# A new timetable for the feed-forward work woven into a tower kernel: each tile's selection in a quarter round of its own

**Trace summary.** How to read it: one execution, slowest core, us unless ns; L and a number is a source line. 1 busy time by engine, 2 the same in 40 slices (tenths; PEclk the granted TensorE clock), 3 DMA queues, 4 the chain that set the end, 5 groups by cost and what they waited for, 6 DMA issues and landing times.

```text
span 6915.3 us, 135962 instructions
## 1 busy us (share of the span) xinstructions
PE 4916.3 (71%) x44522; PEld 3840.7 (56%) x44522; DVE 4543.7 (66%) x14790; ACT 3998.5 (58%) x9660; POOL 4080.6 (59%) x4100
## 2 busy tenths in 40 slices
PE   8887778767786877877787778867788677861111
PEld 7864667366663766456663666546664566721111
DVE  5556777577775767576775777667775767764441
ACT  5554566755675656745666556755667456662322
POOL 0002667656674677746675666745776566757775
PEclk9897877867787878867788778867788677885555
DMA  1000222111221122212221222211221112211111
GB/s 40 22 15 28 58 67 64 46 53 56 62 62 42 56 62 61 58 48 57 60 64 41 58 64 60 58 40 55 61 63 55 51 55 60 62 37 51 52 52 42
DMA packets 182081, 362.74 MB, mean 52 GB/s; under 512 B 88000, under 2 KB 90048, under 8 KB 181184
## 3 DMA queue, kind: packets, MB, share of 16 engines
q0 software_dynamic: 131072, 268.70, 14.1%
q1 hardware_dynamic: 50256, 84.79, 3.9%
HBM read 351.10 MB, written 2.10 MB: 51 GB/s over the span
## 4 chain that ended last, share of the span: by engine, by line
PE 33%; DVE 27%; issue 14%; POOL 14%; ACT 11%; DMA 1%; DVEq 1%; ACTq 0%; SPq 0%; POOLq 0%
POOL ffn L1084 14%; PE psum L437 4%; PE psum L312 3%; DVE dk L716 3%; PE psum L425 3%; DVE ffn L1241 3%; PE psum L344 3%; PE psum L296 2%; PE psum L283 2%; ACT ffn L1194 2%; PE psum L447 2%; PE psum L407 2%; PE psum L284 2%; DVE ffn L1344 2%; DVE ffn L1320 2%
## 5 line engine op out<-in xcount | busy, mean ns | idle before, releaser
L1084 POOL DMA_INDIRECT ffn<-in_kv,ffn x4096 | 4080.4, 996 | 2797.9 <-issue 1860.8
L1194 ACT ACTIVATE ffn<-ffn 128x128 f32<-128x128 f32 x4096 | 1300.0, 393 | 823.3 <-DMA ffn<-in_kv,ffn 819.5
L623 DVE TENSOR_REDUCE ssq<-sq 128x16 f32<-128x512 f32 x640 | 437.3, 683 | 467.9 <-ACT yz L497 405.9
L296 PE MATMUL psum<-cst,yz 128*128 128x128 f32 x2560 | 455.5, 306 | 404.0 <-ACT h L504 231.5
L296 PEld LDWEIGHTS psum<-cst,yz 128*128 128x128 f32 x2560 | 322.3, 156 | 694.7 <-issue 404.6
L283 PEld LDWEIGHTS psum<-wconv,h 128*128 128x128 f32 x4096 | 532.2, 201 | 238.4 <-ACT yz L497 165.8
L283 PE MATMUL psum<-wconv,h 128*128 128x128 f32 x4096 | 591.0, 290 | 77.6 <-ACT yz L497 75.0
L494 ACT ACTIVATE sq<-psum 128x512 f32<-128x512 f32 x640 | 379.2, 592 | 420.6 <-PE psum L284 243.0
L312 PE MATMUL psum<-cst,pl 128*128 128x96 f32 x4096 | 578.3, 290 | 1.0 <-DVE pl L662 0.9
L312 PEld LDWEIGHTS psum<-cst,pl 128*128 128x128 f32 x4096 | 549.1, 209 | 5.3 <-issue 3.3
L425 PE MATMUL psum<-xg,wm 32*64 32x32 f32 x18432 | 487.6, 277 | 82.8 <-DVE dk L716 47.4
(11 more groups left out here) (145 smaller groups left out, 8923.0 us busy)
## 6 DMA issues: line engine op xcount, KB each, us to landing
wm<-in_modes SPq DMA_DIRECT2D x192, 384.0 KB
ffn<-in_kv,ffn POOLq DMA_INDIRECT x4096
tower<-pl SPq DMA_DIRECT2D x512, 2.0 KB
h<-in_x SPq DMA_DIRECT2D x64, 48.0 KB
ffn<-in_consts SPq DMA_DIRECT2D x1, 1497.0 KB, 8.8
ffn<-tower SPq DMA_DIRECT2D x32, 32.0 KB
out<-ffn SPq DMA_DIRECT2D x32, 32.0 KB, 2.3
cst<-in_consts SPq DMA_DIRECT2D x1, 818.0 KB, 4.4
```

The lines of the kernel that those rows point to most:

```text
L296: last = nc.tensor.transpose(t_bank[:, j * P:(j + 1) * P], z[:, j * P:(j + 1) * P], ident)
L623: V.tensor_reduce(ssq[:, b * 64 + (i % 4) * 16:b * 64 + (i % 4 + 1) * 16], sq[:, (i % 2) * BANK:(i % 2 + 1) * BANK].rearrange("p (a c) -> ...
L1084: self.nc.gpsimd.indirect_dma_start(out=self.gb[:, at:at + 128], out_offset=None, in_=self.d["kv"], in_offset=bass.IndirectOffsetOnAxis(ap ...
L1194: last = A(row, row, ACT.Identity, scale=self.wt[:, n * TOPK + k:n * TOPK + k + 1])
```

**Starting point.**

- time, median of 3 runs: 6926.85 us (6919.14 to 6928.48)
- the profiled execution's own time: 6917.17 us
- span of its profile: 6915.3 us
- busy: TensorE (PE) / VectorE (DVE): 4916.3 us (71%) / 4543.7 us (66%)
- busy: ScalarE (ACT) / GpSimd (POOL): 3998.5 us (58%) / 4080.6 us (59%)
- mean granted TensorE clock: 0.765 of full speed
- gathers (GpSimd, indirect DMA): 4096, 996 ns each

**Reference program.**

```python
h = _L0_tok_ref(x, ...)                       # tower: 4 layers of FFT, mixing of modes, inverse FFT, norm
h = _layernorm(h + _L0_attn_ref(h, ...))      # per image, 64 tokens
h = _layernorm(h + _L0_ffn_ref(h, ...))
...
# _L0_ffn_ref, b = image, n = token
q = (x @ Wq).reshape(b, n, HEADS, DIM) * DIM ** (-0.5)
kv_scores, indices = _pk(x, Wq_pk, pk_keys)   # two top-16 of 64 keys, then the top 16 of their sums
ind = indices + offsets[None, None, :, None]
k = jnp.einsum('bnhk,bnhkd->bnhd', kv_scores, keys_table[ind])
v = jnp.einsum('bnhk,bnhkd->bnhd', kv_scores, values_table[ind])
sim = jnp.einsum('bihd,bjhd->bhij', q, k)     # causal, within the image
attn = jax.nn.softmax(jnp.where(causal, sim, neg), axis=-1)
out = jnp.einsum('bhij,bjhd->bhid', attn, v)  # then heads joined, @ Wo
```

**Patch.** Only the timetable is changed. A group's first tile had its selection in a stretch of its own, from 0.15 of a quarter before the round's end to 0.08 after it; the other tiles had theirs from 0.85 before to 0.08 after their quarter's start. Now every tile's selection runs from 0.04 to 0.88 of its quarter. The sums move from 0.13 and on to 0.97 and on, the second attention from 1.0 to 2.2 to 1.9 to 2.97. No instruction, buffer or wait is added or dropped; the engines' queues hold the same events in another order against the tower's.

```diff
-POST = [("h1Tq", 1.0), ("qT", 1.1), ("kT", 1.35), ("s0", 1.45), ("s1", 1.55), ("expa", 1.83), ("pT0", 1.87),
-        ("o0", 1.9), ("pT1", 1.93), ("o1", 1.96), ("oT", 2.0), ("res2", 2.05), ("ln2", 2.08), ("store", 2.2)]
+POST = [("h1Tq", 1.9), ("qT", 2.0), ("kT", 2.2), ("s0", 2.3), ("s1", 2.4), ("expa", 2.65), ("pT0", 2.69),
+        ("o0", 2.73), ("pT1", 2.77), ("o1", 2.81), ("oT", 2.85), ("res2", 2.88), ("ln2", 2.91), ("store", 2.97)]
...
 def tile_events(tile):
-    first = tile % TILES == 0
-    start, end = (-0.15, 0.08) if first else (-0.85, 0.08)
+    start, end = 0.04, 0.88
     events = [(start - 0.03, "hin")]
     events += [(start + (end - start) * n / len(PRE), kind) for n, kind in enumerate(PRE)]
-    events += [(0.02, "expw"), (0.06, "norm")] if first else [(-0.17, "expw"), (-0.12, "norm")]
+    events += [(0.65, "expw"), (0.69, "norm")]
     for u in range(HEADS):
         for p in range(PARTS):
-            events.append((0.13 + (u + (p + 1) / PARTS) / HEADS, "scale%d%d" % (u, p)))
-        events += [(0.15 + (u + 1) / HEADS, "fold%d" % u), (0.16 + (u + 1) / HEADS, "sum%d" % u)]
+            events.append((0.97 + (u + (p + 1) / PARTS) / HEADS, "scale%d%d" % (u, p)))
+        events += [(0.99 + (u + 1) / HEADS, "fold%d" % u), (1.0 + (u + 1) / HEADS, "sum%d" % u)]
     events += [(at, kind) for kind, at in POST]
     return [((tile + TILES) * UNIT + round(at * UNIT), kind, tile) for at, kind in events]
```

**After the run.** Run time went down by 1.2%.

The changed kernel takes 6840.21 us (median of 4 runs, 6833.91 to 6848.85) against 6924.7 us before (4 runs): a ratio of 0.9879, 95% interval 0.9862 to 0.9897, or 84 us less.

What follows compares the result with a forecast made beforehand. The tower's rounds of about 800 us, with the first tile's selection exposed, and a tail paced by gathers were taken as the bound. -175 + 80 - 30 = -125 us gave about 6800 us, 8 times in 10 between 6710 and 6930.

Steps and rivals of the forecast that it cites:

- The burst is exposed by about 60 us a round: At each gap between rounds, the selection of a group's first tile is the chain itself, exposing about 60 us a round.
- spread, it costs 30 to 35 us: Within a round, a spread selection costs perhaps 30 to 35 us, estimated by sharing 166 us of other work.
- gain 25 us a round: In each round, turning the first tile's exposed selection into a spread one gains about 25 us.
- 574 us for a round of the tower alone: In a round, the tower alone takes about 574 us: first gather near 634 us, less 60 us.
- Seven rounds gain 175 us: Over seven rounds, spreading the first tile's selection gains about 25 us each, 175 us in all.
- the second round is lighter by about 30 us: The second round carries a tile less of sums and more than one less of attention, about 30 us back.
- The tail grows by 80 us: After the tower, 112 more gathers are left: 624 x 1.25 = 780 us in place of 700 us, a loss of 80 us.
- The other side: Spread selection stalls the tower's queues as before, above all in the last stage; rounds 800 us, about 6980 us; slower 0.18.

**Why the prediction was nearly right, and which step missed.**

The main cause of the measured 84 us: the first tile's selection is no longer pressed into 0.23 of a quarter of a round, but spread over 0.84 of one. With that one burst put back and all else of the change kept, the kernel took 6998.68 us against 6840.21 us; so the spreading gave 158 us, of which the rest of the change (later sums and attention, the longer tail) cost back 73 us.

The selection is a serial chain of matmuls, copies and many short VectorE instructions; what the tower has between its pieces in the same queue waits in place. At a boundary before, ScalarE stood still for the selection's scores for 11.9 us, and TensorE waited 13.4 us for the tower's step behind them. ScalarE's waits for scores in a round came to 3.4 us after, to 9.2 us with the burst put back, and to 21.4 us with all four selections pressed. Spread, the same work fits into idle time: a full round lasts 785 us in place of 800 us with TensorE (614 against 612 us), VectorE (566 against 564 us) and ScalarE (499 against 498 us) as busy as before. TensorE's wait for VectorE's normalising in a round was 22.5 us before, 13.0 us after, and 24.8 us with the burst put back. The Trainium skill, page "PSUM — Partial Sum Buffer", section "Engine vs sequencer instructions", has the rule: "ScalarE/VectorE/GpSimdE queues are strict FIFO." The trace agrees: with the burst put back, the tower's sums of squares and its normalising stand between the selection's pieces in VectorE's queue from 2935 to 3007 us.

Which wait grows depends on where the selection stands. With the burst moved into the first layer the wait for the normalising was 13.6 us, and matmuls of the attentions and the selection waited 41 us in TensorE's queue, against 16 us in the change. With all four selections pressed the wait for the normalising was 11.9 us, and TensorE waited 52 us for VectorE's copies in the work on modes, against 31 us.

Point by point:

- *The burst is exposed by about 60 us a round; spread, it costs 30 to 35 us; gain 25 us a round.* That the burst costs more than the spread selection holds, but the size is a little high, and so is the working behind it. Rounds 2 to 6 gained 18.4 us each, and by the runs a burst costs 14 to 17 us a round more than a spread selection. Neither the 60 nor the 30 to 35 us was measured by itself. The 60 us was read from GpSimd's wait for the first tile's index, 56.2 us, and that wait by itself is not what the round pays for: with the burst put back into the shifted timetable it was 7.5 us, and the rounds still took 801 us. The 30 to 35 us came from taking 574 us for a round of the tower alone; the changed kernel's first round, which has no selection in it, lasts 551 us (from 16 to 567 us). Part of the gain is paid back later in the round: from the modes of layer 3 to the pointwise head it takes 266 us, against 230 us before. The fourth tile's selection now falls there, but sums and second attention moved too, and no run parts the three.
- *Seven rounds gain 175 us, and the second round is lighter by about 30 us: 205 us in all.* Measured over rounds 0 to 7: 194 us, of them 23 us in round 0, where the burst used to begin, and 46 us in round 1, which carried 393 gathers in place of 512.
- *The tail grows by 80 us.* This is the term that was mis-sized: it grew by 117 us. The gathers set the pace of the tail, as forecast, but three numbers were off the same way. GpSimd stood still 40 us at the tail's start before, not 60 us; 633 gathers were left after, not 624; and they came 1.28 us apart, not 1.25 us. 40 + 512 x 1.28 = 695 us became 633 x 1.28 = 810 us. With the selections pressed to 0.56 of a quarter and the sums moved 0.28 of a quarter forward, 593 gathers were left and the tail took 796 us, so the count of gathers sets it.
- *The other side: the spread selection stalls the queues as the burst did, rounds stay at 800 us, 6980 us.* It did not come, but it was close by: with all four selections over 0.56 of a quarter in place of 0.84, and the sums where the change has them, the rounds took 808 us and the kernel 7051 us. With the first tile's burst kept and the shift made, the forecast of this side nearly came: rounds of 801 us, a tail of 857 us, and 6998.68 us, 73 us slower than before.

The tail's limit is GpSimd's issue of gathers, not the transfers: 634 gathers are busy 616 us of 845 us (0.97 us each) with 0.30 us between them, while the DMA engines are busy 17% of the time. The Trainium skill, page "Perfetto Trace Analysis", section "What "DMA-bound" means", names such a case: an issuing engine's track that is solid with DMA slices, whose window is the generating of descriptors and not the moving of data. The trace agrees but for the 0.30 us between slices.

What stays open: how the 117 us of tail could be had back without pressing the selections together. The one shorter lag that was run saved 50 us in the tail and lost more in the rounds, 19 us in each of rounds 2 to 6.

**What to carry to other kernels.**

Where independent work is woven into in-order queues, how densely its serial chains stand counts, and not only how much room a stretch seems to have: with the same instructions, and busy times of VectorE, ScalarE and GpSimd within 1%, rounds lasted from 784 to 808 us by the timetable alone. A later schedule that smooths the steady state is paid for once at the end; count what is left there in units of the engine that sets the end's pace (here gathers of 1.28 us), and weigh that against the gain of one round times the rounds. To tell a burst's cost from a shift's, put the burst back inside the shifted timetable; a long wait on an engine off the critical path (GpSimd's 56.2 us here) does not give that cost.

**What was not expected of the hardware.**

That even a mild pressing costs: selections pressed from 0.84 to 0.56 of a quarter cost 24 us a round for the four tiles, about 6 us each, where one tile's pressed to 0.23 cost 14 to 17 us, although VectorE (567 against 566 us of a round) and GpSimd (516 against 518 us) did no more. The granted TensorE clock told nothing of it: it was 0.79 in a full round before and after, and 0.78 in the dense one. In the tail it stood at 0.50, the 1.2 GHz level, in every kernel, with TensorE busy 143 of 845 us after, while each gather still took 1.28 us.
